# The first of four fused layers: reciprocals spread by DMA instead of TensorE, steps dealt anew, and another opening

## The chip, the cores and the metric
One core of one Trainium2 chip runs the program. The time is device microseconds of that core, the median over several executions; one more execution was taken with the hardware profiler. Engines are named as the profile names them: PE is TensorE, DVE VectorE, ACT ScalarE, POOL GpSimd, SP SyncE.

## What is computed
`x` is 8 batches of 256 queries by 160 columns, `ctx` 8 batches of 512 keys by 256 columns. Four layers follow each other on the same `x`, all in float32:

```python
x = _L0_xattn_ref(x, ctx_2048, L0_xattn_Wq, ...)
x = _L1_xattn_ref(x, ctx_2048, ...)

# _L0_xattn_ref: 20 heads of 8 columns, two softmaxes per head
text = encoder_hidden_states[:, :TEXT_LEN, :]        # 77 keys
ip = encoder_hidden_states[:, TEXT_LEN:, :]          # the other 435
q = _split_heads(hidden_states @ Wq.T, H)
k = _split_heads(text @ Wk.T, H)
v = _split_heads(text @ Wv.T, H)
out_text = _merge_heads(_attend(q, k, v, sm_scale))
k_ip = _split_heads(ip @ Wk_ip.T, H)
v_ip = _split_heads(ip @ Wv_ip.T, H)
out_ip = _merge_heads(_attend(q, k_ip, v_ip, sm_scale))
out = out_text + IP_SCALE * out_ip
return out @ Wo.T + bo + residual

# _L1_xattn_ref: 20 heads of 64 columns, then a GEGLU
n = _layer_norm(x, ln1_g, ln1_b)
x = x + _attention(n, n, a1_wq, a1_wk, a1_wv, a1_wo, a1_bo)
n = _layer_norm(x, ln2_g, ln2_b)
x = x + _attention(n, context, a2_wq, a2_wk, a2_wv, a2_wo, a2_bo)
x = _geglu_ff(_layer_norm(x, ln3_g, ln3_b), ff_w1, ff_b1, ff_w2, ff_b2) + x
```

The change concerns `L0` alone, and the place where it runs over into the first attention of `L1`.

## The kernel before
`x` stays in SBUF (`xs`) for the whole program. The first layer, `narrow_attention_layer` (tiles `l_...`), takes each batch's 20 heads in five groups of four, so there are 40 groups, `g`; `m` is the batch and `u` the group in it. The program is software-pipelined in steps `t`, one per group, each of four quarters `s`. In step `t` PE makes the scores of group `t` (`score`, L1594, into `pscore0` and `pscore1`), of which DVE takes the two negated maxima per head (`maximum`, L1989); PE turns those of group `t-1` (`turn_max`, L1743), and DVE adds them to a row of the queries (`place_max`, L1996), so that the turned scores of group `t-2` (`turned_scores`, L1609, into `pst`, one buffer) come out with the maximum taken off, and ACT exponentiates them (`exp`, L1850). In the same step the sums over keys weighted by values of group `t-3` (`weighted_sums`, L1711) go to the bank `px`, denominators among their rows, and ACT copies them to `sums`.

The heads of a group lie in strips of 32 partitions. To get there, the projected queries and keys (as a float32r part `hi` and the remainder `lo`) are moved by DMAs of SP into stacks (`stack_queries`, L1517; `stack_keys`, L1533; 33 moves a batch, issued in step u=2 for the next batch), and POOL rounds the stacks (`round_stack`). The projections of the next batch stand between the scores, at the places that tables name: `EARLY` for the first five steps, `PLAN` for the others; `q` is the queries (L1619), `ip`, `text` and `rest` keys (L1626), `v0` to `v3` values (L1632). Where nothing stands, four matmuls of no use fill in (`fill`, L1726), and in the first steps as many as `FILLED` says (`fill_early`, L1734). The banks `pj` and `px` serve all of these in turn; semaphores `pj_read` and `px_read` tell PE when ACT or DVE has taken a bank.

After a batch's five groups, SP has moved the eight denominators per group into `den` (L1539, 40 rows), DVE inverts them (`invert`, L2004, two parts), and PE multiplies by a matrix of zeros and ones, `spread`, to bring each reciprocal to the 16 rows that it belongs to (`spread_recip`, L1749: five float32 products of 128x256 a batch, two, two and one at a time). DVE multiplies them with `sums` into `ot` (`multiply`, L2012), PE makes the output product of the batch (`output`, L1755, ten matmuls), and DVE adds it to `xs` (`add_output`, L2018).

The orders are written out by hand in `build`: each engine goes through `first["part"](t, s)` or `first["step"](t)` for t = 0 to 39. Steps 40 to 42, which only finish the first layer, are interleaved with the first steps of the self-attention behind it (`own`, tiles `a_...`); ahead of its first weighted sums (L563) it needs the first layer complete:

```python
            own["part"](3, 0)
            first["spread_last"]()
            own["part"](3, 1)
            first["output_last"]()
            own["rest"](3)
```

`own["opening"]` prepares that attention from step 24 on: weights are loaded by SP and split by ACT and POOL, and the first layer norm is made.

## Time and profile before

| what | value |
|---|---|
| median of 3 runs | 1495.44 us (1493.89 to 1495.92) |
| the profiled execution | 1495.98 us |
| its span, first to last instruction | 1494.2 us |
| mean granted TensorE clock | 0.994 of full |
| busy: PE, DVE, ACT, POOL | 1465.5, 1077.2, 780.3, 442.7 us |
| first scores of groups 0, 5, 10, 15, 20, 25, 30, 35 | 17.51, 57.44, 93.70, 132.32, 171.10, 209.77, 248.42, 286.85 us |
| first weighted sums of the self-attention (L563) | 366.24 us |

The first layer takes some 324 us of the span, and 42 more in which it runs out beside the layer behind it. A step of the steady part is the time from the first scores of one group to those of the next. In the profile, "busy" counts an engine's instructions in flight; matmuls overlap, so what one costs is the time from its start to the next start rather than its own duration.

### The profile page before, as it was taken

The page shows a single profiled execution, that of the slowest core. Times are in us where ns is not written, and L with a number is a line of the kernel's source. Part 1 is how long each engine was busy: PE and PEld are TensorE (multiplying, and loading weights), DVE is VectorE, ACT ScalarE, POOL GpSimd, SP SyncE. Part 2 cuts the span into 40 slices and gives each one's busy share as a digit, 9 for nine tenths or more (in the row PEclk, how much of TensorE's full clock was granted, in tenths as well). Part 3 has the DMA queues.
Part 4 walks back from the last instruction along what each step waited for, and adds up shares of the span by engine and source line. Part 5 has one row for each costly group of instructions (what it writes and reads, how often), then busy time and mean ns, then how long its engine had stood idle before and what let it go on. Part 6 is the DMA issues. An engine that isn't in the chain of part 4 may idle for free.

```text
span 1494.2 us, 40950 instructions
## 1 busy us (share of the span) xinstructions
PE 1465.5 (98%) x17986; PEld 1161.4 (78%) x17986; DVE 1077.2 (72%) x1509; ACT 780.3 (52%) x1079; POOL 442.7 (30%) x393
## 2 busy tenths in 40 slices
PE   9999999999999999999999999999999999999999
PEld 7556666667888888888787888887888888788799
DVE  6687888866777777776777676776767677686666
ACT  3776676774554556555444444544445454443444
POOL 3443336341322224443122222222222222222310
PEclk8999999999999999999999999999999999999999
DMA  4422222300000200001010100101010020000000
GB/s 142 121 63 63 63 79 79 99 3 24 2 2 2 98 2 2 7 2 33 27 52 2 30 2 2 30 2 30 2 30 2 2 76 2 2 2 2 1 14 22
DMA packets 27212, 45.53 MB, mean 30 GB/s; under 512 B 7392, under 2 KB 15520, under 8 KB 26656
## 3 DMA queue, kind: packets, MB, share of 16 engines
q1 hardware_dynamic: 27040, 42.96, 9.7%
q8 instruction: 141, 2.31, 0.6%
q14 instruction: 31, 0.25, 0.1%
HBM read 29.51 MB, written 1.31 MB: 21 GB/s over the span
## 4 chain that ended last, share of the span: by engine, by line
PE 86%; DVE 6%; ACT 5%; POOL 2%; issue 1%; DMA 0%; SPq 0%; ACTq 0%; POOLq 0%; DVEq 0%
PE a_pj L1037 8%; PE a_pj L1025 5%; PE l_px L1711 5%; PE a_pj L534 5%; PE a_pv L1059 4%; PE l_pst L1609 4%; PE a_px L1059 4%; PE a_px L1077 3%; PE a_px L577 3%; PE a_pscore L958 3%; PE a_pj L543 3%; PE ff_ph L2211 3%; PE l_pscore L1594 2%; PE a_px L563 2%; PE a_pst L979 2%; PE a_pv L563 2%
## 5 line engine op out<-in xcount | busy, mean ns | idle before, releaser
L1312 POOL TENSOR_TENSOR a_key_sum<-a_probs 128x512 f32<-128x512 f32 x120 | 163.1, 1363 | 445.4 <-ACT a_probs L1138 445.3
L1220 DVE TENSOR_REDUCE a_negmax<-a_pscore 128x2 f32<-128x1024 f32 x160 | 195.6, 1223 | 81.0 <-PE a_pscore L958 80.9
L1989 DVE TENSOR_REDUCE l_negmax<-l_pscore 128x2 f32<-128x154 f32 x320 | 202.9, 685 | 53.1 <-PE l_pscore L1594 52.1
L1138 ACT ACTIVATE a_probs<-a_pst 128x1024 f32<-128x1024 f32 x160 | 164.2, 1026 | 140.7 <-PE a_pst L985 140.7
L1850 ACT ACTIVATE l_probs<-l_pst 128x1024 f32<-128x1024 f32 x160 | 164.1, 1026 | 73.3 <-PE l_pst L1609 71.7
L761 POOL TENSOR_TENSOR a_key_sum<-a_probs 128x1024 f32<-128x1024 f32 x40 | 96.9, 2423 | 216.8 <-ACT a_probs L625 216.8
L701 DVE TENSOR_REDUCE a_negmax<-a_pscore 128x4 f32<-128x1024 f32 x80 | 97.7, 1222 | 34.6 <-PE a_pscore L492 34.6
L1037 PE MATMUL a_pj<-a_wv_hi,a_ct 128*128 128x256 f32 x640 | 111.9, 287 | 1.0
L713 DVE RECIPROCAL a_recip<-a_pv 128x256 f32<-128x256 f32 x40 | 70.3, 1757 | 42.6 <-PE a_pv L568 42.5
L1245 DVE RECIPROCAL a_recip<-a_pv 128x256 f32<-128x256 f32 x40 | 70.2, 1756 | 42.5 <-PE a_pv L1068 42.5
L625 ACT ACTIVATE a_probs<-a_pst 128x1024 f32<-128x1024 f32 x80 | 82.0, 1024 | 34.8 <-PE a_pst L518 34.8
L1025 PE MATMUL a_pj<-a_ct,a_wk_hi 64*128 64x512 f32 x640 | 93.5, 391 | 1.0 <-DVE a_ql L1208 0.9
L1127 ACT ACTIVATE a_neg_t<-a_pscore 128x256 fp32r<-128x256 f32 x40 | 15.4, 385 | 148.1 <-PE a_pscore L1085 148.1
L1037 PEld LDWEIGHTS a_pj<-a_wv_hi,a_ct 128*128 128x128 f32 x640 | 89.6, 188 | 2.8 <-DVE a_kl L1208 2.7
L979 PE MATMUL a_pst<-a_qh,a_kh 64*128 64x256 f32 x640 | 90.5, 279 | 1.0 <-ACT a_neg_t L1127 0.7
L1127 ACT ACTIVATE a_v<-a_pj 128x1024 f32<-128x1024 f32 x40 | 41.1, 1027 | 94.1 <-PE a_pj L1037 94.1
L981 PE MATMUL a_pst<-a_qh,a_kl 64*128 64x256 f32 x640 | 90.0, 277 | 0.0
L985 PE MATMUL a_pst<-a_neg_t,a_sel 64*128 64x256 f32 x640 | 89.6, 277 | 0.0
L983 PE MATMUL a_pst<-a_ql,a_kh 64*128 64x256 f32 x640 | 89.4, 276 | 0.0
L1609 PE MATMUL l_pst<-l_q,l_k 32*128 32x256 f32 x640 | 79.7, 326 | 8.3 <-ACT l_probs L1850 7.9
L1609 PEld LDWEIGHTS l_pst<-l_q,l_k 32*128 32x128 f32 x640 | 50.3, 187 | 47.2 <-ACT l_probs L1850 28.1
L1711 PE MATMUL l_px<-l_probs,l_v 128*32 128x256 f32 x1280 | 86.1, 387 | 0.0
(263 smaller groups left out, 3634.0 us busy)
## 6 DMA issues: line engine op xcount, KB each, us to landing
l_ct<-in_ctx_t SPq DMA_DIRECT2D x8, 512.0 KB, 4.4
l_k_stack<-l_k_hi SPq DMA_DIRECT2D x64, 64.0 KB, 2.1
a_ct<-in_ctx_t SPq DMA_DIRECT2D x8, 512.0 KB, 4.7
a_ct<-in_ctx_t SPq DMA_DIRECT2D x16, 256.0 KB, 5.3
l_q_stack<-l_q_hi SPq DMA_DIRECT2D x80, 32.0 KB, 1.9
a_raw_wv<-in_a_wv SPq DMA_DIRECT2D x2, 1280.0 KB, 9.0
l_x<-in_x_t SPq DMA_DIRECT2D x8, 256.0 KB, 4.2
l_k_stack<-l_k_lo SPq DMA_DIRECT2D x32, 64.0 KB, 2.1
```

What stands on the lines that cost most here:

```text
L701: nc.vector.tensor_reduce(to, pscore[:].rearrange("p h (q k) -> p h q k", q=QT), AX.X, ALU.max, negate=True).then_inc(max_done, 1)
L979: mm(pst[:, h, to], kh[OWN[h], kb, i, kt], qh[OWN[h], qb, i, :], start=True, stop=False)
L1025: last = mm(pj[:, t, :], wk[hw][OWN[t], s, u * P:(u + 1) * P], cts[b % 2][OWN[t], hc, s, :], start=k == 0, stop=k == len(C_ROWS) - 1)
L1037: last = mm(pj[:, kt // 2, (kt % 2) * STEP_COLS:(kt % 2 + 1) * STEP_COLS], cts[b % 2][:, hc, 2 * s, kt * P:(kt + 1) * P], wv[hw][:, s, u * ...
L1059: mm((pv, px)[x][t * 32:(t + 1) * 32, 0:SQ], v[:, e % 2, kt, t * D1 + x * 32:t * D1 + (x + 1) * 32], probs[:, t, kt, :], start=kt == 0, st ...
L1138: nc.scalar.activation(probs[:, 2 * i:2 * i + 2, 2 * n:2 * n + 2, :], pst[:].rearrange("p h (k q) -> p h k q", k=2), ACT.Exp, scale=SCALE) ...
L1220: nc.vector.tensor_reduce(to, pscore[:], AX.X, ALU.max, negate=True).then_inc(max_done, 1)
L1312: nc.gpsimd.tensor_tensor(key_sums[n][:, two], probs[:, two, 2 * n, :], probs[:, two, 2 * n + 1, :], ALU.add).then_inc(half_summed, 1)
L1609: last = mm(pst[:, h, i * SQ:(i + 1) * SQ], k4[rows, u, kt * P:(kt + 1) * P], q4[rows, u, :], start=True, stop=True)
L1711: last = mm(px[j * ROWS:(j + 1) * ROWS, 0:SQ], vs[m % 2][:, kt, GROUP * u + j, :], probs[g % 2][:, j, kt, :], start=kt == 0, stop=kt == KT ...
L1850: nc.scalar.activation(probs[g % 2][:, 2 * pair:2 * pair + 2, 2 * n:2 * n + 2, :], pst[:].rearrange("p h (k q) -> p h k q", k=2), ACT.Exp, ...
L1989: last = nc.vector.tensor_reduce(to[:, :, k], pscores[s % 2][:, :, keys], AX.X, ALU.max, negate=True)
```

## The change
1. **Reciprocals are spread by DMA.** The 40 products `spread_recip`, the matrix `spread` and its load go. SP issues five DMAs a batch (`spread_group`), SBUF to SBUF, each taking the eight rows of a group to 128 rows of `rb0` or `rb1`; they stand in step u=0, two batches on, behind `load_inputs`. The reciprocals are computed in four parts of 64 columns (`PIECES`).
2. **The multiply moves to POOL** (`multiply`: 128x512 and 128x768 per batch, at the end of step u=1), and PE waits for the semaphore `multiplied` ahead of the output product, which is split in two (`out0` at (3,3), `out1` at (4,3), five matmuls each), each half with its own DVE addition.
3. **Steps are dealt anew.** Both halves of the weighted sums stand in quarters 0 and 1, `turn_max` in quarter 1; projections stand in quarters 2 and 3 alone. Values and (from batch 2 on) `text` go to `px`, the others to `pj`, and ACT copies `hi` and `lo` of `ip`, `q` and `rest` apart. POOL splits a batch's inputs ahead of rounding the next stack.
4. **The front.** The query moves of groups 0 to 2 are issued by ACT (`ACT_MOVED`); the turned scores and exponentials of group 0 stand at (1,2), (1,3), (2,0), (2,1) instead of (2,0) to (2,3); `EARLY` is dealt anew, and `FILLED` has 12 matmuls instead of 34.
5. **The end.** The last batch's first four groups are inverted, spread and multiplied ahead, the fifth after them; `spread_last` goes, `output_last` has two parts; output halves of batch 6 stand at (42,1) and (42,3). The opening of the self-attention has its layer norm in two parts, some steps later, and SP waits for `inputs_split` ahead of its third load of weights.

The diff, cut to its core:

```diff
-    spread = sb("spread", [P, GROUPS, P], FP32)
+    rb = [sb("rb0", [P, 2, SQ], FP32), sb("rb1", [P, GROUPS - 2, SQ], FP32)]
...
-    EARLY = {(0, 0): ("v3", 0), (0, 1): ("ip", 1), (0, 2): ("v0", 1), (1, 0): ("v1", 1), (1, 1): ("text", 1),
-             (2, 3): ("q", 1), (3, 1): ("v2", 1), (3, 3): ("rest", 1), (4, 1): ("v3", 1)}
-    FILLED = {(0, 3): 8, (1, 2): 4, (1, 3): 8, (2, 0): 4, (2, 1): 6, (2, 2): 4}
-    PLAN = {(0, 1): "ip", (0, 3): "text", (1, 1): "q", (1, 3): "rest", (2, 3): "v0", (3, 1): "v1", (3, 3): "v2",
-            (4, 1): "v3"}
+    EARLY = {(0, 0): ("v3", 0), (0, 2): ("ip", 1), (0, 3): ("v0", 1), (1, 2): ("text", 1), (1, 3): ("v1", 1),
+             (2, 2): ("q", 1), (2, 3): ("v2", 1), (3, 2): ("v3", 1), (3, 3): ("rest", 1)}
+    FILLED = {(1, 0): (4, ("v0", 1)), (2, 0): (4, ("v1", 1)), (2, 1): (4, ("v1", 1))}
+    FIRST_EXPS = {(1, 2): (0, 0), (1, 3): (0, 1), (2, 0): (0, 2), (2, 1): (0, 3)}
+    FIRST_SCORES = {(0, 0): (0, 1), (0, 1): (), (0, 2): (2,), (0, 3): (3,)}
+    PLAN = {(0, 2): ("v3", 0), (0, 3): ("ip", 1), (1, 2): ("text", 1), (1, 3): ("q", 1), (2, 2): ("v0", 1),
+            (2, 3): ("rest", 1), (3, 2): ("v1", 1), (3, 3): ("out0", -2), (4, 2): ("v2", 1), (4, 3): ("out1", -2)}
+    LAST_PLAN = {(ALL - 5, 3): ("norm", 0), (ALL - 4, 3): ("norm", 1),
+                 (ALL + 2, 1): ("out0", B - 2), (ALL + 2, 3): ("out1", B - 2)}
...
+    def exp_at(t, s):
+        if t <= T_LAG:
+            return FIRST_EXPS.get((t, s))
+        return (t - T_LAG, s) if here(t - T_LAG) else None
...
+    ACT_MOVED = 3
+    def move_queries(eng, u):
+        main = u < GROUPS - 1
+        rows = slice(u * ROWS, (u + 1) * ROWS) if main else slice(0, ROWS)
+        for r, half in enumerate(Q_ROLES):
+            eng.dma_start(q_stack[r:P:4, u, :], q_n[half][rows, 0 if main else 1].bitcast(FP32)).then_inc(
+                stacked[u], 16)
...
+        def spread_group(u):
+            place = rb[0][:, u, :] if u < 2 else rb[1][:, u - 2, :]
+            rows = recip[u * DENS:(u + 1) * DENS, :]
+            return sp.dma_start(place, rows.rearrange("s (o q) -> s o q", o=1).broadcast_to([DENS, P // DENS, SQ]))
+        def spread_recips(m):
+            sp.wait_ge(recip_done, m + 1)
+            wait(sp, multiplied, m)
+            for u in range(GROUPS if m < B - 1 else GROUPS - 1):
+                spread_group(u).then_inc(spread_in, 16)
+        def spread_end():
+            sp.wait_ge(recip_done, B + 1)
+            spread_group(GROUPS - 1).then_inc(end_spread_in, 16)
...
             for group in range(2):
-                stack_queries(0, group)
                 stack_keys(0, group)
             sp.dma_start(ident, dram["ident"]).then_inc(ident_in, 16)
             for group in range(2, GROUPS):
                 stack_keys(0, group)
-                stack_queries(0, group)
+                if group >= ACT_MOVED:
+                    stack_queries(0, group)
...
+            if u == 0 and b >= 2:
+                spread_recips(b - 2)
+            if t == STEPS0 - 1:
+                spread_recips(B - 1)
...
-            if what == "s0":
-                pe.wait_ge(recip_done, m + 1)
-                if m == 0:
-                    pe.wait_ge(small_in, 48)
-                spread_recip(0, pj).then_inc(pj_ready, 1)
-                return
             if what == "norm":
                 pe.wait_ge(next_norm.xhat_ready, 1)
                 for i, g in enumerate((0, 1) if m == 0 else (2,)):
                     last = next_norm.turn(g, pj[:, i * SQ:(i + 1) * SQ])
                 last.then_inc(pj_ready, 1)
                 return
-            if what == "out":
-                pe.wait_ge(px_read, px_uses["s2", m] + 1)
-                for qt in range(QT):
-                    last = output(qt, pj)
-                last.then_inc(pj_ready, 1)
+            if what in ("out0", "out1"):
+                if m == 0:
+                    pe.wait_ge(small_in, 32)
+                pe.wait_ge(multiplied, m + 1)
+                output(int(what[3]), pj[:, 0:C]).then_inc(pj_ready, 1)
...
+        def output_last():
+            pe.wait_ge(pj_read, pj_uses["last", B - 1])
             pe.wait_ge(px_read, len(px_uses))
-            pe.wait_ge(recip_done, B)
-            for k in range(3):
-                if k == 2:
-                    pe.wait_ge(last_done, 1)
-                spread_recip(k, last_banks[k]).then_inc(last_ready, 1)
-        def output_last():
-            pe.wait_ge(last_done, 3)
-            for qt in range(QT):
-                last = output(qt, last_y)
-            last.then_inc(last_ready, 1)
+            for k, groups in enumerate((range(GROUPS - 1), [GROUPS - 1])):
+                pe.wait_ge(last_done, k + 1)
+                for qt in range(QT):
+                    last = output(qt, last_y[qt], groups)
+            last.then_inc(pj_ready, 1)
...
-            if here(t) and not V_LAG <= t < ALL - GROUPS:
+            if t >= ALL - GROUPS and here(t):
                 score(t, s)
-            if here(t - T_LAG):
-                turned_scores(t - T_LAG, s)
+            if exp_at(t, s):
+                turned_scores(*exp_at(t, s))
+            if t < V_LAG:
+                for k in FIRST_SCORES.get((t, s), (s,)):
+                    score(t, k)
             if V_LAG <= t < ALL - GROUPS and s % 2 == 0:
                 score(t, s)
                 score(t, s + 1)
-            if s in (0, 2) and here(t - V_LAG):
-                weighted_sums(t - V_LAG, s // 2)
-            if s == 2 and here(t - 1):
+            if s < 2 and here(t - V_LAG):
+                weighted_sums(t - V_LAG, s)
+            if s == 1 and here(t - 1):
                 turn_max(t - 1)
-            if s == 3 and finished(t):
-                finish(*finished(t))
             if projected(t, s):
                 project(*projected(t, s))
-            elif s % 2 and V_LAG <= t < ALL and not (s == 3 and finished(t)):
+            elif s >= 2 and V_LAG <= t < ALL:
                 fill(t, s)
             if (t, s) in FILLED:
-                fill_early(FILLED[t, s], pj if t == 0 else px)
-        return dict(begin=begin, part=part, spread_last=spread_last, output_last=output_last)
+                fill_early(*FILLED[t, s])
...
+                    move_queries(nc.scalar, 0)
             act.wait_ge(marks_placed, 16 * GROUPS)
             act.wait_ge(stacked[0], MOVES[0])
             copy(k4[:, 0, :], k_stack[:, 0, :])
             copy(q4[:, 0, :], q_stack[:, 0, :]).then_inc(first_rounded, 1)
+            for u in range(1, ACT_MOVED):
+                move_queries(nc.scalar, u)
...
+    PIECES = [3, 5, 7, 9]
...
+        def multiply(m):
+            pool.wait_ge(spread_in, DENS_IN * (m + 1))
+            if m > 0:
+                pool.wait_ge(pj_ready, pj_uses["out1", m - 1] + 1)
+            for us, place in ((slice(0, 2), rb[0]), (slice(2, GROUPS), rb[1])):
+                last = nc.gpsimd.tensor_tensor(ot[:, us, :], place[:], sums[:, m % 2, us, :], ALU.mult)
+            last.then_inc(multiplied, 1)
...
             if u == 3 and b + 2 < B:
                 split_inputs(b + 2)
                 split_rest(b + 2)
+            if GROUPS <= t + 3 < ALL:
+                round_stack(t + 3)
...
+            if u == 1 and b >= 2:
+                multiply(b - 2)
...
+            first["spread_end"]()
...
```

**How it moves instructions on PE, steady part.** The first piece is a stretch of PE's list before (from the end of u=4 of one batch to u=1 of the next): L1609 turned scores, L1749 spread products, L1594 scores, L1711 weighted sums, L1626 keys, L1743 the turn.

```order
L1749 MATMUL l_pj<-l_recip,l_spread 128x256 x2
L1609 MATMUL l_pst<-l_q,l_k 128x256 x4
L1594 MATMUL l_pscore<-l_k,l_q 128x512 x4
L1711 MATMUL l_px<-l_probs,l_v 32x256 x8
L1609 MATMUL l_pst<-l_q,l_k 128x256 x4
L1626 MATMUL l_pj<-l_ct,l_wc 128x512 x6
L1609 MATMUL l_pst<-l_q,l_k 128x256 x4
L1594 MATMUL l_pscore<-l_k,l_q 128x512 x4
L1711 MATMUL l_px<-l_probs,l_v 32x256 x8
L1743 MATMUL l_pj<-identity,l_negmax 128x128 x2
L1609 MATMUL l_pst<-l_q,l_k 128x256 x4
L1749 MATMUL l_px<-l_recip,l_spread 128x256 x2
```

The second is the same engine after the change, u=3 of a batch and the start of u=4 (L1642 turned scores, L1627 scores, L1665 values, L1776 half an output product, L1738 weighted sums, L1770 the turn).

```order
L1627 MATMUL l_pscore<-l_k,l_q 128x512 x4
L1738 MATMUL l_px<-l_probs,l_v 32x256 x8
L1642 MATMUL l_pst<-l_q,l_k 128x256 x4
L1738 MATMUL l_px<-l_probs,l_v 32x256 x8
L1770 MATMUL l_pj<-identity,l_negmax 128x128 x2
L1642 MATMUL l_pst<-l_q,l_k 128x256 x4
L1627 MATMUL l_pscore<-l_k,l_q 128x512 x4
L1665 MATMUL l_px<-l_wc,l_ct 128x160 x6
L1642 MATMUL l_pst<-l_q,l_k 128x256 x4
L1776 MATMUL l_pj<-l_wo,l_ot 128x160 x5
L1642 MATMUL l_pst<-l_q,l_k 128x256 x4
```

The weighted sums now stand in two quarters that follow each other, the projection and the half output in the two behind them, and no product reads `l_recip`.

**On PE, in the front.** Before, from the last score of group 0 to the first turned scores (L1734 are the filling matmuls):

```order
L1734 MATMUL l_pj<-l_k 128x256 x8
L1594 MATMUL l_pscore<-l_k,l_q 128x512 x2
L1632 MATMUL l_px<-l_wc,l_ct 128x160 x6
L1594 MATMUL l_pscore<-l_k,l_q 128x512 x2
L1626 MATMUL l_pj<-l_ct,l_wc 128x78 x6
L1594 MATMUL l_pscore<-l_k,l_q 128x512 x2
L1743 MATMUL l_pj<-identity,l_negmax 128x128 x2
L1734 MATMUL l_px<-l_k 128x256 x4
L1594 MATMUL l_pscore<-l_k,l_q 128x512 x2
L1734 MATMUL l_px<-l_k 128x256 x8
L1594 MATMUL l_pscore<-l_k,l_q 128x512 x2
L1609 MATMUL l_pst<-l_q,l_k 128x256 x4
```

After, the same stretch (L1761 fills, L1659 keys, L1665 values):

```order
L1761 MATMUL l_px<-l_k 128x256 x4
L1627 MATMUL l_pscore<-l_k,l_q 128x512 x2
L1770 MATMUL l_pj<-identity,l_negmax 128x128 x2
L1642 MATMUL l_pst<-l_q,l_k 128x256 x4
L1627 MATMUL l_pscore<-l_k,l_q 128x512 x2
L1659 MATMUL l_pj<-l_ct,l_wc 128x78 x6
L1642 MATMUL l_pst<-l_q,l_k 128x256 x4
L1627 MATMUL l_pscore<-l_k,l_q 128x512 x2
```

The turned scores of group 0 stand behind two scores of group 1 instead of five, and sixteen fills ahead of them are gone.

**On ACT, in the front**, after the change (L1818 copies, L1512 the moves of queries, which stood on SP before):

```order
L1818 ACTIVATE l_k_hi<-l_pscore 128x77
L1512 DMA l_q_stack<-l_q_hi 32x256 x2
L1512 DMA l_q_stack<-l_q_lo 32x256
L1818 ACTIVATE l_rest_hi<-l_pscore 128x512
L1818 ACTIVATE l_v<-l_pscore,l_marks 128x20x8 x2
L1818 ACTIVATE l_v<-l_pst 128x20x8 x2
L1818 ACTIVATE l_k<-l_k_stack 128x512
```

The three moves of group 0 stand ahead of the copies of `rest` and values; the six of groups 1 and 2 stand two instructions further on, ahead of the copy of `v3`.

## Rows read from the trace of the kernel before

**Rows 1.** Busy time of each engine, whole span (page).
```profile
PE 1465.5 (98%) x17986; PEld 1161.4 (78%) x17986; DVE 1077.2 (72%) x1509; ACT 780.3 (52%) x1079; POOL 442.7 (30%) x393
```

**Rows 2.** Stretches: us, busy (x) of PE PEld DVE ACT POOL, clock, DMA, GB/s.
```profile
17.50:41.90 24.40, 24.38 (x121) 18.43 (x120) 15.95 (x26) 6.78 (x12) 6.28 (x11) 0.69 0.49 140
57.40:93.70 36.30, 34.38 (x351) 20.61 (x353) 28.67 (x48) 26.57 (x38) 16.86 (x22) 1.00 0.25 67
93.70:132.30 38.60, 37.55 (x372) 23.86 (x373) 30.64 (x52) 26.68 (x38) 14.48 (x20) 1.00 0.23 61
286.80:324.30 37.50, 36.94 (x347) 22.64 (x346) 31.26 (x52) 28.49 (x37) 17.55 (x14) 1.00 0.05 14
324.30:366.20 41.90, 39.10 (x465) 30.49 (x464) 20.65 (x30) 23.25 (x33) 5.59 (x4) 1.00 0.06 22
```

**Rows 3.** The same view, three microseconds of the front.
```profile
27.00:30.00 3.00, 3.00 (x12) 2.34 (x13) 2.33 (x5) 0.00 (x0) 0.96 (x2) 0.50 0.25 61
```

**Rows 4.** The chain of waits, 171 to 210 us, by line.
```profile
by line: PE l_px L1711 25.7%; PE l_pst L1609 19.9%; PE l_pj L1626 9.2%; PE l_pscore L1594 8.5%; ACT l_probs L1850 7.9%; PE l_pj L1755 7.6%; PE l_pj L1743 4.8%; PE l_px L1749 4.3%; PE l_pj L1632 2.9%; PE l_pj L1619 2.9%; PE l_pj L1749 2.9%; 
```

**Rows 5.** Timeline of PE: start us, us, engine, line, operation, tiles, count.
```profile
177.14 1.13 PE L1749 MATMUL l_px<-l_recip,l_spread 128*128 128x256 f32 x4
177.92 0.95 PE L1626 MATMUL l_pj<-l_ct,l_wc 128*128 128x78 f32 x6
...
184.22 0.50 PE L1609 MATMUL l_pst<-l_q,l_k 32*128 32x256 f32 x4
184.65 0.70 PE L1749 MATMUL l_px<-l_recip,l_spread 128*128 128x256 f32 x2
184.99 1.76 PE L1626 MATMUL l_pj<-l_ct,l_wc 128*128 128x512 f32 x6
186.69 0.39 PE L1609 MATMUL l_pst<-l_q,l_k 32*128 32x256 f32 x2
...
187.35 1.07 PE L1711 MATMUL l_px<-l_probs,l_v 128*32 128x256 f32 x16
...
188.86 2.98 PE L1755 MATMUL l_pj<-l_wo,l_ot 128*128 128x160 f32 x20
...
208.51 1.13 PE L1749 MATMUL l_pj<-l_recip,l_spread 128*128 128x256 f32 x4
```

**Rows 6.** Timeline of ACT, the second of two exponentials that follow each other.
```profile
159.10 1.02 ACT L1850 ACTIVATE l_probs<-l_pst 128x1024 f32<-128x1024 f32 x1 [0.60 <-PE l_pst L1609]
```

**Rows 7.** Timeline of SP: first and last of one batch's 33 stack moves.
```profile
271.95 0.52 SPq L1533 DMA_DIRECT2D l_k_stack<-l_k_hi  x1
...
293.30 0.59 SPq L1517 DMA_DIRECT2D l_q_stack<-l_q_lo  x1
```

**Rows 8.** DMA issues (the page): queue, count, KB each, median us to landing.
```profile
l_k_stack<-l_k_hi SPq DMA_DIRECT2D x64, 64.0 KB, 2.1
```

**Rows 9.** Groups by line and shape, 93.7 to 286.8: busy, mean ns, idle before.
```profile
L1989 DVE TENSOR_REDUCE l_negmax<-l_pscore 128x2 f32<-128x870 f32 x100 | 105.6, 1056 | 0.1
L1989 DVE TENSOR_REDUCE l_negmax<-l_pscore 128x2 f32<-128x154 f32 x100 | 31.5, 315 | 28.5 <-PE l_pscore L1594 28.0
L2004 DVE RECIPROCAL l_recip<-l_den 40x128 f32<-40x128 f32 x10 | 9.4, 935 | 0.0
L2084 POOL TENSOR_TENSOR l_k_lo<-l_k_lo,l_k_hi 128x512 fp32r<-128x512 f32 x5 | 6.4, 1280 | 24.3 <-PE l_pst L1609 24.3
L2012 DVE TENSOR_TENSOR l_ot<-l_pj,l_sums 128x512 f32<-128x512 f32 x5 | 3.5, 692 | 0.1
```

**Rows 10.** Timeline of the front, ACT's first exponential and PE's fills before it.
```profile
29.06 2.08 PE L1734 MATMUL l_px<-l_k 128*128 128x256 f32 x8
32.33 1.02 ACT L1850 ACTIVATE l_probs<-l_pst 128x1024 f32<-128x1024 f32 x1 [5.51 <-PE l_pst L1609]
```

**Rows 11.** Timeline of PE at the first layer's end.
```profile
358.75 1.13 PE L1749 MATMUL l_px<-l_recip,l_spread 128*128 128x256 f32 x4
...
366.24 1.07 PE L563 MATMUL a_pv<-a_probs,a_v 128*32 128x256 f32 x16 [0.58 <-DVE xs L2018]
```

317 lines of the change are left out of this document (161 added, 156 removed), and 2 rows, old and new, of the table AT.

## The prediction

> **What bounds the kernel now.** The page comes first: PE (TensorE) is busy 98% of the span [rows 1], so time falls only where PE loses work or a wait, or gets its clock back. Busy time by stretch says where that can be [rows 2]. From 366.2 us on nothing changes; the change acts on the first layer and on the 42 us in which it runs out. In a steady batch (93.7 to 132.3 stands for five) PE idles 1.05 of 38.6 us and no other engine is busy for over 31: PE's own list of work is the bound. The front differs: from 17.5 to 41.9 the granted clock averages 0.69, and a three-microsecond stretch [rows 3] has 0.50, the lower level of 1.2 GHz instead of 2.4, with PE busy throughout. The chain of waits over a steady batch of 39 us [rows 4] runs through PE's lines nearly alone; ScalarE's exponentials hold 7.9% of it, the spread products (L1749) 7.2%.
>
> **Steady batches on PE.** From the timeline [rows 5], start to next start: turned scores .43 (184.22 to 184.65), those with a score pair .66 (186.69 to 187.35), `rest` 1.70 (184.99 to 186.69), and `ip`, of the same shape, as much at most; `text` .95 and an output product 2.98 by duration, of which some .07 overlaps: .88, and 1.46 for half an output. By the chain's shares, half the weighted sums are 25.7% of 39 us over ten, 1.00, and a turn 4.8% over five, .37; `q` is 1.13. Spreads cost .78 (177.14 to 177.92), .34 (184.65 to 184.99) and 1.13 (208.51): **2.25 us a batch, all removed**.
> The second gain is order. Two exponentials in a row start 1.62 us apart [rows 6]: 1.02 and .60 of waiting for the turned scores between, since `pst` is one buffer. No quarter of a step can be shorter. Now the quarters are uneven (weighted sums in the even ones, a projection or nothing in the odd ones) and PE waits. After the change quarter 0 is .66+1.00 and quarter 1 .43+1.00+.37: 3.5 with rounding. The other two hold projections: u0 (`v3`, `ip`) 1.62+2.08; u1 (`text`, `q`) 1.62+1.62; u2 (`v0`, `rest`) 1.73+2.13 (`v0`, twice as wide as other values, taken at 1.07); u3 and u4 (values, half an output) 1.62+1.89 each. Together 17.8, with 5×3.5 for the first quarters **35.3**, which is 3.3 below 38.6: the 2.25 and the idle 1.05. The other bound takes the busy 37.55 less 2.25 and adds .4 of idle where a quarter's work is under 1.62: 35.7. I take 35.3, where each part has its row. Five batches: **−16.5** (−14.5 at the bound). The batch before, 57.4 to 93.7, has one spread and no output product, but 1.9 us idle; its own sum, fills in place of outputs, is 35.0: **−1.3**. The last (37.5 us, .56 idle) loses two spreads and takes twelve more filling matmuls and an output half: **−1.1**.
>
> **What takes that work over.** Five DMAs a batch, 128 KB each, on SP's queue. SP issues 33 stack moves from 271.95 to 293.30 [rows 7], .6 us each, so the five take 3 us. They stand behind those moves and two input loads: issued by 10.6 us from the start of u0 on, landed 2.1 later by the moves of 64 KB [rows 8], 4.2 if time goes with bytes. POOL then multiplies, 128x512 and 128x768, all in SBUF; its subtraction of 128x512 is 1.28 us [rows 9], so 1.28+1.92 = 3.2 us a batch for an engine that is busy 14.5 of 38.6. It stands at the end of u1 behind rounding of stacks: start 4.6 us into u2 at latest, end .8 into u3, and the first output half comes 5.6 into u3. **Slack 4.8 us, so its cost is 0.** In turn DVE loses three multiplies of .69 (512 wide) and less, 1.8 us a batch.
> The rows already hold what speaks against this edit: 1.28 us on POOL for a shape that takes DVE .69 from PSUM. The Trainium skill (GPSIMD Engine Reference, Elementwise — side-by-side cycle accounting) finds GpSimd 1.96 times slower on two inputs, 4497 to 2293 ns for 2048 elements, and keeps DVE for elementwise work as the rule; by its figure 1280 elements are an estimated 2.8 us. Trace and page agree, and neither 2.8 nor 3.2 reaches the slack: by either the sum is the same.
>
> **The front.** The first exponential starts at 32.33, after ScalarE waited 5.51 us for PE [rows 10]. Before it stand scores, projections and 20 filling matmuls, and 8 of those took 2.08 us at half clock, .26 each. Now the turned scores of group 0 come half a step sooner and 12 fills stay of 34. Twenty-two fills at .26 are 5.7 us, some at full clock and so cheaper, and part of them only covered waits for DVE's maxima: four scores of 1.056+.315 us per group [rows 9], 27.4 for five groups where the stretch from 17.5 to 57.4 has 39.9. Bounds 0 (maxima and stacks set each start) and −8 (all fills at half clock, and an exponential chain that starts six us sooner gives two more); I take **−2.5**, nearer 0, as the clock falls during work that stays. The nine query moves leave SP's queue, 9×.6 = 5.4 us, for ScalarE's, where six of them (3.6) stand before the take of `v3` and so before the first projection of values of batch 1; SP's own six key moves in front of the first group shrink by three, 1.8 us, of which the first group gains none, since its keys are then issued first and its queries by ScalarE only after `text` is taken. Price 0, ends −1 and +2.
> The Trainium skill (DMA: Bandwidth & Descriptors, Issuing engines are not separate DMA queues) says that issuing from several engines saves sequencer time alone, "usually small relative to the DMA itself". Here .6 of issuing stands beside 2.1 of landing, and three issues are as long as a landing; by the rule the move brings nothing, as in the sum.
>
> **The tail**, 324.3 to 366.2. PE loses two spreads of batch 6 (.78+.34 by their like [rows 5], 1.1) and the last batch's three, which begin at 358.75 [rows 11] and are five products against the five of a batch: 2.25. The last output product goes in two parts, the larger ahead of the last group's multiply; DVE's addition and the .58 us wait before L563 at 366.24 stay. New is a chain of the last group: denominators by DMA 2.1, reciprocal 1.9 (.935 for 128 columns), spread DMA 2.1, multiply .4, in all 6.5 us, beside a1's steps 2 and 3. The three wide steps give back .1: 1.1+2.25+.1 = **−3.5**, and 0 to +3 if that chain ends last.
>
> **Sum.** −2.5−1.3−16.5−1.1−3.5 = −24.9. The profiled run took 1495.98 (span 1494.2), the median is 1495.44: **1470.5**.
>
> **Rivals.**
> (a) *The clock stays full in the front.* The work from 24 us on is another in the new order. Averaged 0.69 over 24.4 us, the clock cost 7.5 us of full-clock time; if three quarters of it came off: 5.5, so 1465. Against: PE was fully busy before and during the fall. Chance .15.
> (b) *DVE becomes the bound.* In u3 and u4 it has four pairs of maxima, 5.5, a placing of maxima and half an addition (.4 each, estimated from the .69 of 512 elements), and a reciprocal piece (.935 for half a batch, so .5): 6.8 of 7.0 us [rows 9]. If maxima slip behind additions that wait for PE, three steps a batch lose .5: 1.5 over five batches, **1478**. For: the numbers leave .2. Against: DVE was busy 30.6 of 38.6, so it has 28.8 of 35.3 now. Chance .2.
> (c) *The multiply comes late, slower than before.* POOL works in order and its multiply waits for DMAs issued behind 33 others; PE then stands before the first output half of every batch, scores queued behind. It decides once the multiply ends 4.8 us later than worked out; each us beyond costs six, one a batch. 9.5 us late: 1470.5+6×4.7 = **1499**. Against: a landing would need over 11 us instead of 2.1 to 4.2. Chance .04.
> (d) *The front gives nothing, and ScalarE's issues delay it*: 1474. Chance .06.
> The forecast keeps .55.
>
> **How the numbers follow.** A change of .2% (3 us) is about what a measurement of this kernel can tell. The forecast's own bounds are 1465 (front −8) and 1475 (steady 35.7, front 0). The low end, 1461, takes (a) in together with a front near its bound; the high end, 1480, takes (b) in and the tail's +3; (c) stays out. Slower than 1498.4 holds (c): .04. Between lies a milder (c): .03. Faster: .93.
>
> **What would show it.** Right: starts of groups 7.0 to 7.1 us apart from t=10 to 34; no product of `recip`; PE never idle before the output halves; ScalarE as the releaser of PE's idle time for under .5 us a batch. (b) shows as PE idle before scores (L1627) with DVE's maxima as releaser, in u3, u4 and u0; (c) as idle before L1776 with POOL as releaser; (a) as PEclk above .9 in the first stretch; a late last group as PE idle before the second part of the last output. The forecast is wrong if a steady batch takes over 36 us, if t=5 starts later than 57.4, or if a1's L563 comes after 366.24−24.9+3.

## The result and the profile after

| | before | changed |
|---|---|---|
| median of 20 runs | 1493.97 us | 1489.68 us |
| lowest and highest run | 1490.99 to 1495.92 | 1481.47 to 1495.67 |
| ratio | | 0.9969, 95% interval 0.9956 to 0.9982 |
| span of the profiled execution | 1494.2 us | 1488.4 us |

The change is faster by some 4 us, .3%, where 25 were forecast. Two things stand in this table: most of the gain is missing, and the changed kernel scatters over 14 us where the old one stays within 5.

The first weighted sums of the self-attention (L563 before, L566 now) start at 360.50 instead of 366.24, so the 5.8 us between the two spans arose ahead of them. Laid out by the starts of groups:

| stretch | forecast | measured | from starts |
|---|---|---|---|
| start to t=5 | -2.5 | 0.0 | 57.44 to 57.40 |
| t=5 to 10 | -1.3 | -1.4 | 36.3 to 34.8 long |
| t=10 to 35 | -16.5 | -9.3 | 193.2 to 183.9 |
| t=35 to 39 | -1.1 | -1.0 | 30.0 to 29.0 |
| t=39 to the self-attention's sums | -3.5 | +6.0 | 49.4 to 55.4 |

The forecast had its last border at t=40. Drawn there, by the first turned scores of group 38 (324.48 before, 312.65 now), the last two rows read -1.1 and +6.1.

The busy time by stretch, now of the changed kernel, has the answer to [rows 2] (same columns: us, busy and count of PE, PEld, DVE, ACT, POOL, then clock, DMA share, GB/s):

```profile
92.20:127.50 35.30, 34.95 (x364) 21.98 (x364) 28.58 (x50) 27.33 (x38) 18.07 (x23) 1.00 0.34 83
127.50:162.80 35.30, 34.95 (x361) 22.01 (x360) 29.05 (x51) 27.33 (x38) 16.48 (x20) 1.00 0.32 81
199.00:240.80 41.80, 37.81 (x365) 24.44 (x364) 30.08 (x58) 27.23 (x38) 24.03 (x25) 0.92 0.41 127
340.00:370.00 30.00, 23.84 (x302) 21.12 (x306) 18.58 (x21) 11.24 (x15) 5.09 (x3) 0.83 0.13 34
```

An undisturbed batch takes 35.3 us, as forecast, of which PE idles .35. One batch (199 to 240.8) takes 41.8, and in the tail PE is busy for 23.8 of 30 us with the clock at 0.83. These are two separate stalls. Two of the rows on what PE waited for up to 362 us name them (us in total, times, longest):

```profile
PE a_pscore L495 <- DVE a_negmax L704: 4.9, 1, 4.9
PE l_px L1665 <- ACT l_sums L1818: 4.5, 2, 3.7
```

**The stall in step t=28** (13.0 us instead of 7.1). Timelines of PE, ACT, POOL and SP around it, the latest row first:

```profile
228.05 1.57 PE L1665 MATMUL l_px<-l_wc,l_ct 128*128 128x160 f32 x6 [3.70 <-ACT l_sums L1818]
...
227.61 0.38 ACT L1818 ACTIVATE l_sums<-l_px 128x256 f32<-128x256 f32 x1 [4.22 <-POOL l_ot L2173]
...
224.56 3.02 POOL L2173 TENSOR_TENSOR l_ot<-l_rb,l_sums 128x512 f32<-128x512 f32 x2 [4.24 <-DMA l_rb<-l_recip]
...
213.24 3.73 SPq L1557 DMA_DIRECT2D l_rb<-l_recip  x5
```

Each row waits for the one below it: PE cannot use `px` because ACT has not copied the sums in it; ACT may not overwrite the old sums before POOL has multiplied them; POOL waits for the spread DMAs; SP issued the first of these 14.3 us after u=0 began (198.98), where the prediction's 10.6 for the end of the five put it at 7.6. And the matmuls after the stall (1.57 us for six that took .90 before) run at half clock, which costs again. The wait on `multiplied` that decided stands in `copy_sums`, at quarter 1 of u=3, some 24.4 us behind u=0. The prediction had looked only at the one ahead of the output half, in quarter 3.

**Why SP was late.** All 40 issues of the spread DMA, by line: shortest, median and longest in ns.

```profile
L1557 SPq DMA_DIRECT2D l_rb<-l_recip x40: 602/764/3967, 100.8 to 343.3; - x40
```

The first two of five take .67 us each, the others up to 4: in all 6.9 to 7.2 us in five of the first six batches (as from 100.8 to 107.7 and from 246.9 to 253.8), not the 3 of the forecast. The exception is the stalled batch itself, where the five took 3.7. That did not bring the data sooner: from the first issue to the start of POOL's multiply it is 11.3 us there, and 10.9 to 11.8 in the five other batches in which POOL waited for the DMAs. The forecast had 5.1 to 7.2 for both together. And the chain of waits over an undisturbed batch, 128 to 163, which before held PE and ACT alone [rows 4]:

```profile
by line: SPq L1544 24.0%; PE l_px L1738 17.2%; SPq L1512 14.8%; PE l_pst L1642 11.6%; ACT l_probs L1858 5.9%; PE l_pj L1659 4.5%; issue 4.2%; PE l_pscore L1627 4.2%; PE l_pj L1652 3.3%; PE l_pj L1770 3.2%; PE l_px L1665 3.1%; ACT l_v L1818 
```

SP's stack moves (L1544, L1512) are 39% of it, in a batch that shows no stall yet. From one batch's first move to the next's SP takes 35.9 us (112.3 to 148.2: 22.0 of stack moves, 7.1 of spreads, 6.7 of loads and denominators with what waiting is in them), then 37.1 and, with the weights between, 38.2, where PE's batch is 35.3. It falls back, which the start of each batch's stack moves shows against the start of the step u=2 that issues them (called SP's lag below):

| first stack move behind u=2, us, for batches | 2 | 3 | 4 | 5 | 6 | 7 |
|---|---|---|---|---|---|---|
| before | 6.1 | 7.9 | 7.9 | 7.9 | 8.0 | 7.9 |
| changed | 4.2 | 6.2 | 6.7 | 8.4 | 10.5 | 4.6 |

Before, the moves start right behind the move of the step's denominators (116.55, the stack moves from 117.22), which stands ahead of them on SP and waits for ACT's copy of the sums; hence a constant. Now that copy comes sooner and 4.2 is the floor, and SP slips to 10.5, until PE's own stall of 6 us lets it catch up. The slip differs between executions: before the stall it reached 7.9 in e0's profile and 6.9 in e1's, which are the same kernel up to there.

**The stall in the tail.** SP, DVE and PE:

```profile
331.84 5.73 SPq L1557 DMA_DIRECT2D l_rb<-l_recip  x4
337.67 1.12 SPq L1550 DMA_DIRECT2D l_den<-l_sums  x1
...
341.56 1.74 DVE L2056 RECIPROCAL l_recip<-l_den 8x256 f32<-8x256 f32 x1 [6.32 <-DMA l_den<-l_sums]
...
344.61 0.80 PE L495 MATMUL a_pscore<-a_qkh 64*128 64x256 f32 x4 [4.91 <-DVE a_negmax L704]
```

The last group's denominators are ready at 334.1 (ACT's copy is 333.74 and .36 long), but their move stands on SP behind four spread DMAs. DVE waits 6.3 us for it in order, the self-attention's maxima behind; PE then waits 4.9 us and comes back at half clock until 353.7. PE also waits 3.3 us for ACT's exponentials in this stretch, where it waited 1.1 before.

### The profile page after: what moved, and what is told of

It is laid out like the page before. It is cut to its first block, busy times and chain, and to the rows that moved or that the text cites. A ratio compares the mean times of both kernels' runs of the same rounds, so it can differ in the third digit from the quotient of the medians.

```text
span 1488.4 us, 40832 instructions
## 1 busy us (share of the span) xinstructions
PE 1450.5 (97%) x17896; PEld 1150.8 (77%) x17896; DVE 1065.7 (72%) x1510; ACT 784.4 (53%) x1079; POOL 463.2 (31%) x406
## 3 DMA queue, kind: packets, MB, share of 16 engines
q1 hardware_dynamic: 31904, 47.59, 11.4%
## 4 chain that ended last, share of the span: by engine, by line
PE 81%; DVE 6%; ACT 5%; POOL 3%; SPq 2%; issue 2%; DMA 1%; ACTq 0%; POOLq 0%; DVEq 0%
PE a_pj L1039 8%; PE a_pj L1027 5%; PE a_pj L537 5%; PE a_pv L1061 4%; PE l_px L1738 4%; PE a_px L1061 4%; PE l_pst L1642 3%; PE a_px L1079 3%; PE a_px L580 3%; PE a_pscore L960 3%; PE a_pj L546 3%; PE ff_ph L2253 3%; PE a_px L566 2%; PE a_pst L981 2%; PE a_pv L566 2%; ACT l_probs L1858 2%
## 5 line engine op out<-in xcount | busy, mean ns | idle before, releaser
L1642 PE MATMUL l_pst<-l_q,l_k 32*128 32x256 f32 x640 | 81.5, 332 | 8.8 <-ACT l_probs L1858 6.0
L1738 PE MATMUL l_px<-l_probs,l_v 128*32 128x256 f32 x1280 | 87.2, 391 | 0.0
L1642 PEld LDWEIGHTS l_pst<-l_q,l_k 32*128 32x128 f32 x640 | 49.8, 188 | 47.2 <-ACT l_probs L1858 31.6
```

What stands on the lines that cost most here:

```text
L1642: last = mm(pst[:, h, i * SQ:(i + 1) * SQ], k4[rows, u, kt * P:(kt + 1) * P], q4[rows, u, :], start=True, stop=True)
L1738: last = mm(px[j * ROWS:(j + 1) * ROWS, 0:SQ], vs[m % 2][:, kt, GROUP * u + j, :], probs[g % 2][:, j, kt, :], start=kt == 0, stop=kt == KT ...
```

## The experiments

All ratios compare with runs of the kernel before on the same chip; its medians on the four chips lie between 1493.4 and 1493.8, so medians of the experiments can be compared too. What is said of single steps is from one profile each. e0 has no edit: the changed kernel again.

> The changed kernel once more, unedited. Its runs so far spread from 1481 to 1496 us where the kernel before stays within 5 us. Theory: two stalls that hang on when DMAs land (a 5.9 us longer step t=28, where ACT waits for POOL's multiply and POOL for the spread DMAs behind the weight loads; and 4.9 us in the tail, where PE waits for DVE's maxima). Another profile should then show t=28 at another length, between 7.1 and 14 us, and the batches without weight loads again at 35.3 us. Rival: the spread is the clock in the front; then the start of group 5 moves by several us between the two profiles and t=28 stays at 13.

Median 1490.14 us, ratio 0.9978 (0.9965 to 0.9991). The theory's sign came: t=28 took 9.36 us instead of 13.01. Group 5 started at 56.1 instead of 57.4, which is not the rival's several us. Undisturbed batches are 35.3 to 35.4 again. Between these two profiles the stall moved more than the front.

**e1: the last denominators first.**

```diff
-            if t == STEPS0 - 1:
-                spread_recips(B - 1)
             if here(t - V_LAG):
                 move_dens(t - V_LAG)
+            if t == STEPS0 - 1:
+                spread_recips(B - 1)
```

> SP issues the move of the last group's denominators ahead of the four spread DMAs of the last batch instead of behind them. Theory: DVE's reciprocal of the last group waits for that move (6.3 us idle), the self-attention's maxima stand behind it on DVE, PE waits 4.9 us for them, and the clock then stays at half for some 11 us. With the move first it lands some 4 to 5 us sooner: PE's wait falls below 1 us, the clock stays full over the tail, and the time falls by 6 to 10 us against the changed kernel. Rival: the spread DMAs, now later, hold the last multiply, and the stall only moves on to the output product: less than 2 us gained. Second rival: DVE's wait is short but PE waits on ACT instead: under 3 us.

Median 1484.52, ratio 0.9942 (0.9929 to 0.9955), so 5.6 us below e0. In its timelines of SP and DVE the move is issued at once and DVE's wait is gone:

```profile
333.58 0.56 SPq L1550 DMA_DIRECT2D l_den<-l_sums  x1
...
335.30 1.74 DVE L2056 RECIPROCAL l_recip<-l_den 8x256 f32<-8x256 f32 x1 [0.62 <-DMA l_den<-l_sums]
```

From t=39 to the self-attention's sums it takes 47.6 us against 55.4, at full clock from 304 on: 7.8 us back, 1.8 less than before the change, where 3.5 were forecast. That is the best case: in the profiles of e3 to e13, which all have this edit, the stretch takes 47.6 to 50.9 us. This profile has a new loss too: t=36 to 38 took 9.3, 11.5 and 8.8 us instead of 6.9, 7.6 and 8.0 at half clock, ACT having waited 1.9 us for the last stack moves.

**e2: weight loads sooner; e3: both edits.**

```diff
-                if d == OPEN:
+                if d == OPEN - 3:
                     own["load_weights"](range(2))
```

> SP issues the first two weight loads of the self-attention three steps sooner (t=21 instead of 24), so that they no longer stand before and share the DMA engines with batch 3's spread DMAs. Theory: step t=28 (13.0 us) returns to 7.1 to 7.6 us, with POOL's multiply ended before ACT's copy of the sums, and the half clock behind it goes: 6 to 7 us less than the changed kernel, 35.3 us in that batch. Rival: POOL's in-order work (rounding and splitting of those weights) is what makes the multiply late; then the step stays above 10 us. The early loads could delay t=22 to 23 by a us through the stack moves.

> Both edits. If the two stalls are independent, the gains add: 12 to 16 us below the changed kernel, 1474 to 1478 us, and the runs agree within 5 us instead of 14. If one clock or DMA event ties them together, less than the sum. Left of the forecast's 24.9 would be the front (2.5 that did not come) and some of the tail.

e2: median 1491.43, ratio 0.9979 (0.9963 to 0.9994), no gain. e3: 1484.41, 0.9933 (0.992 to 0.9947), as e1. In e2's profile t=28 is 7.1 us, but t=34 is 9.9 and t=36 to 37 are at half clock; in e3's, with the same edit, t=28 is 12.0. So the place of the weight loads does not decide whether the multiply is late: in e3 SP still issued batch 3's spreads at 213.6, 13.1 behind u=0, and the rival (POOL's own work) fails too, as POOL idled 6.25 us for the DMA there. The loss moved with SP's lag, which was the next theory.

**e4: POOL issues the spread DMAs; e6: two of five are issued.**

In GpSimd's step, and gone from SP's for batches 0 to 5 (with a semaphore of their own); then e6, on SP:

```diff
+            if u == 0 and b >= 2:
+                pool.wait_ge(recip_done, b - 1)
+                wait(pool, multiplied, b - 2)
+                for k in range(GROUPS):
+                    spread_group(k, nc.gpsimd).then_inc(pool_spread_in, 16)
```

```diff
-            for u in range(GROUPS if m < B - 1 else GROUPS - 1):
+            for u in range(GROUPS if m == 0 else 2):
```

> On top of e1: the spread DMAs of batches 0 to 5 are issued by POOL in step u=0 instead of SP. Theory: SP's queue has become as long as a batch. Its five broadcast issues take 6 to 7.7 us there (3 were forecast), beside 22 us of stack moves, so the start of the stack moves falls back from 4.2 to 10.5 us behind u=2 over five batches, until the multiply is late (t=28) and the last batch's moves are (ACT waits for them in t=36). With POOL issuing, SP should start each batch's moves 4 to 5 us after u=2 in every batch, t=28 and t=34 to 37 show no stall (7.1 and 6.9), and the time falls to 1475 to 1479 us, 6 to 9 below e1. Rival: POOL pays for issuing in SP's place, its roundings come late and PE waits for them: steps over 7.3 us in u0 and u1, not faster than e1.

> On top of e1: from batch 1 on only two of the five spread DMAs are issued (reciprocals of groups 2 to 4 of a batch are those of batch 0, which the output shows). Leaves three DMAs a batch away and nothing else. If SP's time for them is the cause, SP's fall-back ends as in e4 (stack moves 4 to 6 us behind u=2), no stall in t=28 and 34 to 37, and the time is within 3 us of e4. If the landing or the bytes on the DMA engines were the cause, the same; if POOL's order were, t=28 stays above 7.5.

e6 leaves out three of the five spread DMAs from batch 1 on, so that the sums of groups 2 to 4 are multiplied by the reciprocals of batch 0. In both, the stack moves start 4.2 us behind u=2 in batches 4 to 7, in e4 from batch 2 on. e6: median 1476.25, range 1475.4 to 1476.7, ratio 0.9883 (0.9869 to 0.9898): 8.3 us below e1, and its four runs lie within 1.3 us. Two DMAs cost SP 1.4 to 1.7 us a batch, and from t=10 to 35 it took 176.8 us, 16.3 less than before the change, where 16.5 were forecast for the full kernel. In single executions the full list gets there too: e1's profile has 177.4 for this stretch, e10's below 176.7.

e4: median 1486.57, ratio 0.9949 (0.9933 to 0.9966), not better than e1. SP's lag is cured, t=28 is 7.09, and yet t=33 takes 12.7. POOL's and SP's timelines:

```profile
243.47 2.35 POOL L1519 DMA_DIRECT2D l_rb<-l_recip  x4 [4.11 <-issue]
...
257.24 3.02 POOL L2174 TENSOR_TENSOR l_ot<-l_rb,l_sums 128x512 f32<-128x512 f32 x2 [6.01 <-DMA l_rb<-l_recip]
```

```profile
244.19 0.44 SPq L462 DMA_DIRECT2D a_raw_wv<-in_a_wv  x1
244.67 2.57 SPq L463 DMA_DIRECT2D a_raw_wv_rest<-in_a_wv  x1
```

An issue takes POOL .6 us, but that is not all that it costs there: in four of the six batches POOL then stands idle for 4.1 to 6.1 us between two of the five, as in the first row, with nothing in the profile that it waits for. Here it puts four of the five off by 4.1 us (the first went out at 238.68). The profile's page of e4 has the landings, which those of the changed kernel lack:

```profile
l_rb<-l_recip POOLq DMA_DIRECT2D x30, 128.0 KB, 5.8
```

So the median DMA of this kind lands 5.8 us after its issue, where the prediction took 2.1 to 4.2. In the stalled batch they go out within a us of the 1.9 MB of value weights and the last lands over 11 us after the last issue; one batch before, beside the 1.9 MB of query and key weights, it was 10.6; with no such load 3.8 to 6.6. The multiply ended 28.4 us behind u=0. By an estimate from these rows it would have ended at 24.3 without the idle spell, and at 21 to 24 with a landing as in the batches without loads; e10 below shows no stall at 24.7. It took both. So e6 does not part SP's time from the engines' load, as its expectation said; e4 does in part: SP's list is what delays SP, and the landing beside the weights is a second way to a late multiply.

**e5: no early fills; e10: three times as many.**

```diff
-    FILLED = {(1, 0): (4, ("v0", 1)), (2, 0): (4, ("v1", 1)), (2, 1): (4, ("v1", 1))}
+    FILLED = {}
```

```diff
-    FILLED = {(1, 0): (4, ("v0", 1)), (2, 0): (4, ("v1", 1)), (2, 1): (4, ("v1", 1))}
+    FILLED = {(1, 0): (12, ("v0", 1)), (2, 0): (12, ("v1", 1)), (2, 1): (12, ("v1", 1))}
```

> On top of e1: FILLED is empty, the last 12 early filling matmuls go. If the fills only take PE's time (some at half clock: 12 x .3 = 3.6 us at most), group 5 starts up to 3 us sooner. If waits for maxima and the half clock set the starts, group 5 starts within 1 us of e1. Rival: the clock falls sooner or returns later without them, and group 5 starts later than in e1.

> e1 with 36 early fills (12 at each of the three places) instead of 12: about the 34 of the kernel before, in the new order. If fills in the front cost what PE takes for them, 24 more at .14 (full clock) to .3 (half clock) put group 5 off by 4 to 7 us against e1's 56.1, and the time by as much. If they keep the clock up, as rival (a) of the prediction would have it, the clock averages above .8 from 24 to 48 us and group 5 starts no later than in e1.

e5: median 1478.37, ratio 0.9907 (0.9893 to 0.9922), 6.1 below e1; group 5 starts at 53.1, 3.0 sooner, so of its gain some 3 us are the front; the rest may go with t=36 to 38, which are at full clock in this profile (6.9, 7.6, 8.0), less 3.5 us lost in t=23 and t=28. e10: 1482.53, ratio 0.9914 (0.989 to 0.9939, which reaches into e1's interval), its runs 13.6 us apart; group 5 starts at 55.3, not later than e1's 56.1. Busy time in the front, first the changed kernel, then e10:

```profile
36.00:39.00 3.00, 3.00 (x12) 2.22 (x12) 2.00 (x3) 0.30 (x1) 0.00 (x0) 0.50 0.91 267
42.00:45.00 3.00, 3.00 (x30) 1.27 (x32) 2.80 (x7) 1.01 (x2) 0.00 (x0) 0.50 0.23 59
45.00:48.00 3.00, 3.00 (x31) 1.54 (x23) 0.85 (x3) 1.73 (x3) 0.95 (x2) 0.75 0.26 66
```

```profile
36.00:39.00 3.00, 3.00 (x23) 2.44 (x22) 2.11 (x5) 0.94 (x1) 0.00 (x0) 0.98 0.93 271
42.00:45.00 3.00, 3.00 (x44) 1.53 (x41) 2.68 (x7) 1.78 (x3) 0.10 (x1) 1.00 0.10 27
```

With 24 more fills the clock is back at 2.4 GHz by 36 us; in the changed kernel it is still at 1.2 at 45. Some ten us less at half clock paid for the fills. With none, PE has less to do at half clock, and the clock was back by 42. Over all profiles, group 5 starts at 53.0 to 55.6 with no early fills (e5, e8, e9, e12), at 54.8 and 55.3 with 36 (e13, e10), and with the change's twelve at 55.7 to 57.5 in eight and at 59.8 in e3. So the twelve are the worst of the three, but their best profile is .1 behind the worst with none.

**e7: SP issues the first batch's query moves again.**

```diff
-    ACT_MOVED = 3
+    ACT_MOVED = 0
...
             for group in range(2):
+                stack_queries(0, group)
                 stack_keys(0, group)
```

> On top of e1: all query moves of the first batch are issued by SP again, as before the change, none by ACT. Forecast of the prediction: worth 0, ends -1 and +2. If ACT's issuing is what holds the take of v3 (ACT idle 3.9 us ahead of it in the changed kernel), v3 is taken at some 19 us and PE's waits in steps 0 and 1 (.6, .4, .5) shrink; group 5 starts up to 1 us sooner. If SP's keys then come later than queries, the first scores start up to 1.8 us later than 17.4 and everything moves with them.

Median 1484.69, ratio 0.9949 (0.993 to 0.9968): e1's within .2 us. The first scores start at 17.4 in both, group 5 at 57.4 against 56.1, which is no more than two profiles of the same kernel differ. As far as these runs can tell, ACT's issuing buys nothing and costs nothing, as priced.

**e8: the halves of the multiply told apart; e9: e8 with POOL issuing.** POOL's two instructions each count `multiplied` up, the other waits on it are doubled, and ACT's copies wait for the half they need:

```diff
-            if u == 0 and m > 1:
-                act.wait_ge(multiplied, m - 1)
+            if u in (0, 2) and m > 1:
+                act.wait_ge(multiplied, 2 * m - 3 + u // 2)
```

> e5 (last denominators first, no early fills), and POOL's multiply tells its two halves apart: ACT's copies of the sums of groups 0 and 1 wait for the first half alone, 1.85 us sooner. Theory: what is left in e5's middle is t=23 and t=28 at 8.8 us where 7.1 is the step's length, each 1.7 to 1.8 us behind the end of POOL's second half. With the finer wait both fall to 7.1 to 7.3 if SP lags as in e5: 1475 +- 1.5 us, 3 to 4 below e5, and the runs agree more closely. Rival: the output half in the same step wants the whole multiply 2 us later, and the wait only moves there: same as e5 within 1 us.

> e8 with the spread DMAs issued by POOL as in e4. In e4 SP kept its place (4.2 us in every batch) but POOL's multiply of batch 4 came 12 us after its DMAs were issued, beside the load of the value weights, and t=33 took 12.7 us. If that load is what delays it, t=33 stays long (over 10 us) here too and e9 is 3 to 8 us slower than e8. If e4's stall was chance, e9 is as fast as e8 or 1 us faster.

e8: median 1479.58 (1472.55 to 1489.13), ratio 0.9906 (0.9877 to 0.9934): not below e5. Its t=23 and t=28 are 7.09 both, but that is no test of the finer wait: SP lagged less than in e5, the multiply of batch 3 ended 24.3 us behind u=0, and e10 with the plain wait has 7.09 at 24.7. SP's moves for the last batch start 8.1 behind u=2 and t=36 to 38 take 8.3, 11.4 and 13.1 us. e9: 1481.11, ratio 0.9923 (0.9903 to 0.9943). In its profile t=33 is 7.4 with the multiply ended at 26.9, where the plain wait has 9.4 at 26.6 (t=28 in e0). So the finer wait is worth some 2 us in such a step, and nothing else stalls: span 1474.1. Its runs reach to 1489 all the same, so one clean profile says little of the median.

**e11: ACT's wait for the last moves later; e12, e13: all edits.** The profiles so far suggested that SP's lag comes home in t=36 where it does not in t=28: t=36 is longer than 8 us with lags of 7.4 us and more, and 6.9 with lags up to 5.8. For t=37 e4 spoke against it already: 11.7 us with a lag of 4.2.

```diff
-    WV_HI = [(12, 0), (12, 1), (12, 3), (13, 0), (13, 1), (13, 3)]
+    WV_HI = [(12, 2), (12, 3), (13, 0), (13, 1), (13, 2), (13, 3)]
```

> On top of e1: ACT's rounding of the value weights, ahead of which it waits for the last batch's stack moves, starts at (36,2) instead of (36,0). If that wait is what lets the clock fall in t=36 to 38, a profile in which SP lags by over 7 us shows 6.9, 7.6 and 8.0 us for these steps instead of 9.3, 11.5 and 8.8, and the time falls by some 3 to 7 us against e1 (1484.5), unless t=28 takes it. Rival: the fall comes from PE's own work in the last batch; then the steps are as long as in e1 with ACT's wait gone.

> Denominators first (e1), spread DMAs issued by POOL (e4), halves of the multiply told apart (e8), no early fills (e5), the later wait (e11). If nothing else stalls: a first layer of 16 to 20 us less than before, 1472 to 1476 us, runs within 6 us. If POOL's issuing costs steps beside the value weights' load (t=33), 1478 to 1482.

> e12 with 36 early fills in place of none. The front of e10 had the clock back at 36 us instead of 46, and group 5 at 55.3 for 1.7 us later first steps. If that holds every time, group 5 starts at 54 to 56 us and the time is within 2 us of e12; if it was chance, group 5 starts at 58 to 62 and the time is 3 to 6 us above e12.

e11: median 1481.44, ratio 0.9914 (0.9894 to 0.9933), 3.1 below e1, though the two intervals just touch. Its profile had its stall in t=28 (11.2) and a lag of 5.7 after it, so it is no clean case; t=36 was 6.9, but t=37 and 38 were 8.9 and 8.6. e13 decides: with the lag at 4.2 in every batch and no wait of ACT on moves, t=37 takes 11.7 us at a clock of 0.54:

```profile
283.40:295.20 11.80, 11.39 (x69) 6.57 (x68) 6.12 (x10) 8.88 (x13) 8.61 (x10) 0.54 0.22 25
```

So that theory fell, as e4's t=37 had it. SP's lag is not needed for the half clock in t=36 to 38; ACT's wait may have been one way into it. e13 had its stall in t=33 (10.1, POOL waiting 5.96 us for the spreads beside the value weights, as in e4), and e12 had 7.9 there and 10.1 in t=38.

e12: median 1479.51, ratio 0.9919 (0.9894 to 0.9944). e13: 1477.82, ratio 0.9888 (0.9873 to 0.9903), the best of the kernels that compute everything, 16 us below the kernel before; e5, with two small edits, has 1478.37 and an interval that overlaps it. In e13 group 5 started at 54.8 with the clock back by 35 us: e10's front twice over.

**All profiles on t=28.** In the kernels with all five DMAs on SP and the plain wait, the end of POOL's multiply of batch 3 orders the step, wherever the weight loads and the fills stand (all in us, the first two rows behind the start of t=25):

| | e2 | e10 | e1 | e5 | e0 | e11 | e3 | e7 | changed |
|---|---|---|---|---|---|---|---|---|---|
| SP's first spread | 11.2 | 12.2 | 12.1 | 12.4 | 12.7 | 12.8 | 13.1 | 13.8 | 14.3 |
| end of the multiply | 24.7 | 24.7 | 25.6 | 26.6 | 26.6 | 27.5 | 27.6 | 28.3 | 28.6 |
| length of t=28 | 7.1 | 7.1 | 7.7 | 8.8 | 9.4 | 11.2 | 12.0 | 12.5 | 13.0 |

The 3.9 us between the ends in e2 and in the changed kernel cost 5.9 in the step; part of the difference is matmuls at half clock behind the wait.

## Why the prediction was wrong

- **PE's steady batch** was right to a tenth: 35.3 us forecast, 35.3 measured. Its parts were not: PE's busy time fell by 2.6 (37.55 to 34.95), not 2.25, and its idle time by .7 (1.05 to .35), not 1.05. The two errors cancel, which is luck; the idle .4 of the other bound is near what came.
- **t=5 to 10 and the last batch**: -1.3 and -1.1 forecast, -1.4 and -1.1 measured (to t=40).
- **"The five take 3 us"** is the step that failed. It took SP's price from moves of 32 rows and applied it to DMAs that write 128 rows of 1 KB. They took 6.9 to 7.2, and 3.7 in one batch. The landing was too cheap as well: issue and landing together were 5.1 to 7.2 in the forecast and 10.9 to 11.8 in the trace. The prediction never summed SP's own list; 22 + 3 from its own rows, with denominators and loads, would have shown an engine filled to near 30 of 35.3 us; with the true 7 it is a second bound. The page's busy times leave issuing out, so SP stands in no row of [rows 1] or [rows 2].
- **"Slack 4.8 us, so its cost is 0"** failed twice over. The multiply ended 23.4 to 28.6 us behind u=0 in batches 0 to 3, for a forecast of some 22, by SP's lag and by the 4 us that issue and landing took longer; and the deadline was wrong: ACT's copy of sums in u=3, quarter 1, comes ahead of the output half. In the changed kernel the copies that wait for batches 0 to 2 stand at 116.6, 151.9 and 188.5, and POOL's multiply of these batches ends at 115.6, 151.7 and 188.5: slack 1.0, .3, .0. The multiply itself takes 3.0 us where 3.2 were forecast.
- **Rival (c)**, a late multiply, was the right kind of event with its cause named (in order, behind 33 moves), at a chance of .04. It was priced as the same delay in every batch; it came as a lag that adds up and then bursts once, 5.9 us at t=28, with .4 behind it in t=29 and .8 in t=23. e6 takes it away and the 16.5 are there (16.3).
- **The tail, -3.5**: +6.0. The forecast did say that a chain of the last group could end last, and gave it 0 to +3. It took DVE's part as only a link of the chain and not as something that holds the self-attention's maxima, and it missed the order on SP: four spreads ahead of the denominators' move. e1 returns 7.8 us of these 9.5. The other 1.7, and up to 5.0 in the profiles of e3 to e13, did not come; PE waits some 2 us more for ACT's exponentials there (3.3 against 1.1 in its own and in e1's), a wait that the sum left out.
- **The front, -2.5**: 0. The exponentials did start sooner (26.55 against 32.33), but the half clock lasted from 26.0 to 46.5 us, 20.5 instead of 17.1. Two profiles of the changed kernel differ by 1.3 us here. The profiles with 0, 12 and 36 early fills show that the fills matter, and not in one direction.
- **ACT's issues at 0** were right (e7). The Trainium skill's sentence on this (DMA: Bandwidth & Descriptors, Issuing engines are not separate DMA queues), that sequencer time is "usually small relative to the DMA itself", holds for one DMA and misleads for a queue: here 7 us of issuing per batch on one sequencer made it fall behind, and giving them to another (e4) put SP back in its place, though the time did not fall, as POOL paused between issues and the DMAs landed later.
- Rival (b), DVE as the bound, did not come: u3 and u4 are 7.09 us. Rival (a) did not either: the clock averages 0.68 from 17.4 to 40.8.

The range (1461 to 1480) holds e5, e6, e8, e12 and e13 and not the kernel itself. What came lies where the prediction had put a milder late multiply, at .03 beside the .04 of rival (c).

**Left open.** Why the third and fourth of five DMAs take SP 2 us and more to issue, and why POOL pauses between its own, no run shows. What lets the clock fall in t=36 to 38 in some profiles (e1, e2, e4, e8, e10, e11, e12, e13 have longer steps there, the others not) costs up to 10 us and is not explained: not by ACT's wait, not by SP's lag. A load of the value weights placed clear of batch 4's spreads was not tried, as its buffer is in use by the first layer until then.

## What to carry to other kernels

When a change takes work off the busiest engine by DMA, add up the issuing engine's own list for one period, with the price of a DMA of that shape: a queue that is as long as the period shows no stall for several batches and then one large one. Take a buffer's deadline from the first wait on its semaphore in every engine's order, not from the use one has in mind. And put small moves that somebody waits for in order ahead of large ones on the same queue.
